# Cross-attention in a fused transformer layer: alternating the banks of turned probabilities, and regrouping who evicts them and when they are summed

## The chip, the cores and the metric

The kernel runs on one core of one Trainium2 chip. The metric is the device time of one execution in microseconds, lower is better. TensorE (PE) does matmuls and transposes into PSUM, VectorE (DVE) and ScalarE (ACT) read PSUM, GpSimd (POOL) works in SBUF alone, and SyncE (SP) starts the transfers.

## The reference

The layer is x + cross-attention(layernorm(x)), then x + causal attention with rotary positions, then x + a gated feed-forward with four-bit weights. Only the cross-attention matters here. There are 512 query rows (4 batches of 128, taken as one sequence), 8192 context rows (4 x 2048), 16 heads of 64:

```
q, k, v -> 8-bit grids (q, k per row; v per column over all 8192 rows)
attn = softmax(q @ k.T)                          # per head: 512 x 8192
s = max(attn) / 255 ; attn = round(attn / s) * s # unsigned, per row
out = attn @ v                                   # 512 x 64 per head
```

The program writes exp(score + bias) with a bias such that the row's largest value is 255, rounded to a 16-bit integer; so no second pass quantises the probabilities. The division by the row's sum comes last, on the 64 output columns.

## The kernel before, in words

The stage is `attend_quantised`. Its work comes in 64 **units**, one for each head and tile of 128 query rows (4 tiles per head). A unit is 128 x 8192 scores in 8 **chunks** of 1024, and it passes through the engines thus:

- PE (`scores`, L838): two matmuls of 512 columns per chunk into one of two PSUM buffers (`at_score`).
- DVE (`copy`, L957): copies the chunk from PSUM to `at_sc` in SBUF and takes its row maximum; after the eighth, `find_max` and `make_bias` (L962, L969).
- ACT (`exps`, L1055): two exponentials of 4096 columns, called e=0 and e=1 here. They write 16-bit probabilities in place, over the first quarter and the third quarter of `at_sc` (over score chunks 0 and 1, and 4 and 5).
- The first 4096 probabilities are turned by a DMA (`dma_start_transpose`, SP) into `at_probt_dma`. The other 4096 are turned by PE, in four **turned chunks** k = 0 to 3 of 8 transposes each (`turns`, L853), into one of two PSUM banks of `at_turn`, from which DVE or ACT evicts them to `at_probt` (`turned_out`: L975 on DVE, L1062 on ACT).
- PE (`sums`, L863, and `dma_sums`, L875): the products with v, accumulated per unit in `at_outp`. After the fourth unit of a head DVE multiplies with the inverse sums (`output`, L989) and POOL moves the result out.

The order of work is written out by hand. All engines go through the same loop of **slots**, one for each unit n, and each slot has 8 **steps** c = 0 to 7. At step c of slot n PE computes the scores and DVE makes the copy of the chunk that stands two steps on: `ORDER = (2, 3, 6, 7, 4, 0, 1, 5)` gives the chunk by position, so steps 0 to 5 hold positions 2 to 7 of unit n+1, steps 6 and 7 positions 0 and 1 of unit n+2. Step 5 is therefore the last copy of unit n+1, of score chunk 5. Behind the scores of each step PE does a piece of the finishing of unit n-1 (`finish_slot`): transposes, sums. Each engine works strictly in its program order, and they are tied by these waits:

- the scores of a step wait until the copy two before has ended (`copied`), since they go into its buffer;
- a copy waits for its scores (`filled`) and until what stands in its place in `at_sc` has been read: the copy of chunk 4 for turned chunks 0 and 1 of the unit two back, the copy of chunk 5 (step 5) for all four turned chunks of it, chunks 0 and 1 for the DMA.

```python
                elif c in (4, 5):
                    dve.wait_ge(turned, TURNED0 + 4 * (h - 2) + 2 * (c - 4) + 2)
```

(c is the score chunk here.) The unit two back from the one that is copied at step 5 of slot n is unit n-1, the one that `finish_slot` handles in the same slot.

- ACT's order is e=0 of unit n, three evictions of unit n-1, e=1 of unit n.
- `dma_sums` waits for the quantised values of its head (`v_quantised`, POOL L803).

Of the kernel before, what the change touches and what calls it, by code (L numbers as in the profile page):

```python
# [19 lines left out]
U16 = mybir.dt.uint16  # L20
# [4 lines left out]
T = B * S // P  # L25
HEADS, HD = 16, 64
# [640 lines left out]
def attend_quantised(chip, q_t, exp_scale, heads, v_scale, col, twice, o, ident32, ident16, x_d, x, stores):  # L667
# [7 lines left out]
    nc = chip.nc  # L675
    SLOTS = 2 * T
    SC = 1024
    CH = NKV // SC
    GB = SC // P
# [3 lines left out]
    LN_TOP = float(np.log(255.0))  # L683

    ORDER = (2, 3, 6, 7, 4, 0, 1, 5)
    BANK = (0, 1, 1, 0)
    QUARTERS = ((1, 3), (2, 0))
    vmax = v_scale[:, 1, :]
    vs_turned, vs_step, vs_reduced = chip.sem("vs_turned"), chip.sem("vs_steps"), chip.sem("vs_reduced")
# [5 lines left out]
    turned, out_v, out_s = chip.sem("at_turned"), chip.sem("at_out_vector"), chip.sem("at_out_scalar")  # L695
    summed, dma_summed = chip.sem("at_summed"), chip.sem("at_dma_summed")
# [5 lines left out]
    COPIED0, EXP0, TURNED0, DMA0, OUT0, SUMMED0, DSUM0, INV0, TAKEN0, MOVED0 = 2, 4, 8, 16, 1, 4, 2, 4, 2, 2  # L702
    with ExitStack() as ctx:
# [18 lines left out]
        probt = [chip.sb(ctx, f"at_probt{k}", [P, GB, P], F16) for k in range(4)]  # L722
# [101 lines left out]
        def _(pe):  # L824
# [17 lines left out]
            def turns(g, n, k):  # L842

                if k == 0:
                    pe.wait_ge(exp_done, EXP0 + 2 * g + 2)
                    pe.wait_ge(out_s, OUT0 + 3 * g)
                elif k == 2:
                    pe.wait_ge(out_v, g + 1)
                elif k == 3:
                    pe.wait_ge(out_s, OUT0 + 3 * g + 1)  # L850
                for b in range(GB):
                    at = k * SC + b * P
                    last = nc.tensor.transpose(turn[BANK[k]][:, b, :], prob[n % 2][1][:, at:at + P].bitcast(F16),  # L853
                                               ident16[:])
                last.then_inc(turned, 1)

            def sums(g, n, k):
                if k == 1:
                    pe.wait_ge(out_v, g + 1)
                else:  # L860
                    pe.wait_ge(out_s, OUT0 + 3 * g + (1, None, 2, 3)[k])
                for b in range(GB):
                    last = nc.tensor.matmul(outp[n // T][:, n % T, :], probt[k][:, b, :], v_int[n // T][:, EC // P + k * GB + b, :],  # L863
                                            start=False, stop=False)
                last.then_inc(summed, 1)

            def dma_sums(i, g, n, half):
                if half == 0:
                    if n % T == 0:
                        head = 2 * i + n // T  # L870
                        pe.wait_ge(v_quantised, head + 1)
                        pe.wait_ge(o_taken, TAKEN0 + head + 1 - 2)
                    pe.wait_ge(dma_turned[n % 2], DMA0 + 16 * (i * (SLOTS // 2) + n // 2 + 1))
                for b in range(half * 2 * GB, (half + 1) * 2 * GB):
                    last = nc.tensor.matmul(outp[n // T][:, n % T, :], probt_dma[n % 2][:, b, :], v_int[n // T][:, b, :],  # L875
                                            start=(b == 0), stop=(b == 4 * GB - 1))
                if half == 1:
                    last.then_inc(dma_summed, 1)

# [7 lines left out]
            def finish_slot(i, n, c):  # L887

                ii, m = (i, n - 1) if n else (i - 1, SLOTS - 1)
                g = i * SLOTS + n - 1  # L890
                if c == 0:
                    turns(g, m, 0)
                    turns(g, m, 1)
                elif c == 2:
                    turns(g, m, 2)
                elif c == 3:
                    dma_sums(ii, g, m, 0)
                elif c == 4:
                    turns(g, m, 3)
                elif c == 5:  # L900
                    sums(g, m, 0)
                    sums(g, m, 1)
                elif c == 6:
                    sums(g, m, 2)
                    sums(g, m, 3)
                elif c == 7:
                    dma_sums(ii, g, m, 1)

            def body(i, first, last):
# [25 lines left out]
                body(i, i == 0, i == PAIRS - 1)  # L935
            for c in range(CH):
                finish_slot(PAIRS, 0, c)

        @block.vector
        def _(dve):  # L940
# [29 lines left out]
                                        ALU.mult, ALU.add).then_inc(bias_ready, 1)  # L970

            def turned_out(g):
                dve.wait_ge(turned, TURNED0 + 4 * g + 2)
                dve.wait_ge(summed, SUMMED0 + 4 * (g - 1) + 2)
                nc.vector.tensor_copy(probt[1][:].bitcast(U16), turn[BANK[1]][:].bitcast(U16)).then_inc(out_v, 1)  # L975

            def total_sum(head, j):
                dve.wait_ge(exp_done, EXP0 + 2 * T * (head + 1))
# [5 lines left out]

            def output(head, j):
                dve.wait_ge(inv_step, INV0 + 2 * head + 2)
                dve.wait_ge(dma_summed, DSUM0 + T * (head + 1))
                dve.wait_ge(o_moved, MOVED0 + head + 1 - 2)
                nc.vector.tensor_tensor(o_pair[j][:], outp[j], inv[j][:].unsqueeze(2).to_broadcast((P, T, HD)),  # L989
                                        ALU.mult).then_inc(o_taken, 1)  # L990

            def body(i, first, last):
                for n in range(SLOTS):
                    g = i * SLOTS + n
                    for c in range(CH):
                        ahead, pos = (n + 1, c + AHEAD) if c + AHEAD < CH else (n + 2, c + AHEAD - CH)
                        if not (last and ahead >= SLOTS):
                            copy(i, ahead, pos)

                        if c == 1 and not (first and n == 0):  # L1000
                            turned_out(i * SLOTS + n - 1)
                        done = None if n % T > 1 or first and n < 2 else 2 * i - 1 + n // T
                        j = (n // T + 1) % 2
                        if done is not None and n % T == 0 and c == 5:
                            total_sum(done, j)
                        if done is not None and n % T == 0 and c == 6:
                            inverse(done, j)
                        if done is not None and n % T == 1 and c == 0:
                            output(done, j)
                        if c == 5 and not (last and ahead >= SLOTS):  # L1010
                            find_max(i * SLOTS + ahead, ahead)
                            make_bias(i * SLOTS + ahead, ahead)
# [27 lines left out]
        def _(act):  # L1040
# [23 lines left out]
            def body(i, first, last):  # L1064
                for n in range(SLOTS):
                    g = i * SLOTS + n
                    exps(i, g, n, 0)
                    if not (first and n == 0):
                        for k in (0, 2, 3):
                            turned_out(g - 1, k)  # L1070
                    exps(i, g, n, 1)

            each_pair(act, body)
            for k in (0, 2, 3):
                turned_out(HEADS * T - 1, k)
            act.wait_ge(out_s, OUT0 + 3 * HEADS * T)
    chip.loads += 1
# [774 lines left out]
```

## Time and profile before

| | us |
|---|---|
| median of 3 runs | 2849.79 (2849.28 to 2851.23) |
| the profiled execution | 2849.09 |
| its span, first to last instruction | 2847.3 |
| PE busy | 2580.7 (91%) |
| DVE busy | 1833.1 (64%) |
| ACT busy | 1041.4 (37%) |
| POOL busy | 554.3 (19%) |
| projection of keys and values, before the stage | to about 1417 |
| cross-attention stage (`attend_quantised`) | about 1417 to 2145 |

The span is what the trace covers; the profiled execution's own time is 1.8 us more. A row of the timeline gives the start, the duration, the engine with its line, the operation, output<-input, and in brackets the idle time of that engine before it with what ended it. Consecutive instructions of one kind are merged (x8, x16). PEld rows are the weight loads of PE, which run beside its matmuls. A matmul's end is modelled, so intervals on PE are best read from start to start.

### The profile page before, as it was taken

How to read it: one execution, taken by the hardware profiler on the slowest of the kernel's cores; microseconds unless marked ns; L12 is line 12 of the kernel's file. 1: busy time of each engine (PE TensorE's matmuls, PEld its weight loads, DVE VectorE, ACT ScalarE, POOL GpSimd, SP SyncE). 2: the span in 40 equal slices, each digit the busy share in tenths (PEclk: the TensorE clock that was granted, in tenths of full speed). 3: DMA queues.
4: the chain of work that ended last, by engine and by line, in shares of the span. 5: the costliest groups of instructions: out<-in, count | busy, mean ns of one | idle time of the engine just before them, and what ended most of it. 6: DMA issues, size and time to landing. Idle time of an engine off the chain costs nothing. (4 is left out here: it accounts for less than half of the span.)

```text
span 2847.3 us, 42128 instructions
## 1 busy us (share of the span) xinstructions
PE 2580.7 (91%) x16680; PEld 1315.8 (46%) x16680; DVE 1833.1 (64%) x2736; ACT 1041.4 (37%) x929; POOL 554.3 (19%) x206
## 2 busy tenths in 40 slices
PE   6999999999999999999967777777777999999998
PEld 3444444444444444444434444444444448544443
DVE  5855555555555555555488999999983434667673
ACT  3111111111111111111278999999992215311100
POOL 0500000000000000000055664654631280100100
PEclk9999999999999999999999999999998995899999
DMA  6233443443344344334377889788865214000000
GB/s 244 59 101 99 118 103 87 112 110 89 95 125 109 75 110 119 93 91 118 93 183 185 187 199 207 182 197 206 187 134 209 89 60 76 1 16 1 15 4 30
DMA packets 557198, 321.52 MB, mean 113 GB/s; under 512 B 401953, under 2 KB 533281, under 8 KB 552353
## 3 DMA queue, kind: packets, MB, share of 16 engines
q1 hardware_dynamic: 557088, 319.91, 44.2%
q8 instruction: 87, 1.43, 0.2%
q14 instruction: 23, 0.18, 0.0%
HBM read 149.95 MB, written 69.21 MB: 77 GB/s over the span
## 5 line engine op out<-in xcount | busy, mean ns | idle before, releaser
L502 PE MATMUL kv_acc<-kv_whi,kv_xthi 128*128 128x512 f16 x2048 | 777.4, 380 | 5.3 <-DVE kv_xtlo L558 5.3
L502 PE MATMUL kv_acc<-kv_wlo,kv_xthi 128*128 128x512 f16 x2048 | 777.4, 380 | 0.0
L502 PE MATMUL kv_acc<-kv_whi,kv_xtlo 128*128 128x512 f16 x2048 | 777.2, 379 | 0.0
L957 DVE TENSOR_SCALAR_CACHE_REDUCE at_sc<-at_score 128x1024 f32<-128x1024 f32 x512 | 609.7, 1220 | 26.0 <-PE at_score L838 21.6
L1055 ACT ACTIVATE at_sc<-at_sc,at_bias,at_qs 128x4096 uint16<-128x4096 f32 x128 | 484.8, 3791 | 0.9 <-DVE at_bias L969 0.9
L545 ACT ACTIVATE kv_parts<-kv_key 128x1024 f16<-128x1024 f32 x64 | 67.6, 1057 | 863.5 <-DVE kv_key L583 863.5
L502 PEld LDWEIGHTS kv_acc<-kv_whi,kv_xthi 128*128 128x128 f16 x2048 | 200.6, 98 | 247.9 <-DVE kv_xtlo L558 5.8
L502 PEld LDWEIGHTS kv_acc<-kv_whi,kv_xtlo 128*128 128x128 f16 x2048 | 200.7, 98 | 242.4 <-issue 1.4
L502 PEld LDWEIGHTS kv_acc<-kv_wlo,kv_xthi 128*128 128x128 f16 x2048 | 200.6, 98 | 241.9 <-issue 1.1
L564 DVE SCALAR_TENSOR_TENSOR kv_key<-kv_acc,kv_bias 128x512 f32<-128x512 f32 x128 | 88.5, 691 | 339.7 <-PE kv_acc L502 339.7
L853 PE MATMUL at_turn<-ident,at_sc 128*128 128x128 f16 x2048 | 150.4, 223 | 122.2 <-DVE at_probt L975 91.8
L783 POOL MEMSET at_magic<- 128x1 f32 x1 | 0.1, 98 | 1293.5 <-POOLq L405 1293.5
L853 PEld LDWEIGHTS at_turn<-ident,at_sc 128*128 128x128 f16 x2048 | 122.9, 99 | 199.4 <-DVE at_probt L975 122.9
L1062 ACT ACTIVATE at_probt<-at_turn 128x1024 uint16<-128x1024 uint16 x192 | 188.6, 1015 | 39.9 <-PE at_turn L853 39.9
L798 POOL TENSOR_TENSOR at_v_raw<-at_v_raw,at_vi 128x4096 f32<-128x4096 f32 x16 | 142.5, 8907 | 221.5 <-DMA at_v_raw<-values 221.5
L838 PE MATMUL at_score<-x,at_q 128*128 128x512 f16 x512 | 154.8, 391 | 30.5 <-DVE at_sc L957 26.9
L595 DVE SCALAR_TENSOR_TENSOR kv_val<-kv_acc,kv_bias 128x512 f32<-128x512 f32 x128 | 88.0, 688 | 143.7 <-PE kv_acc L502 140.0
L838 PE MATMUL at_score<-at_kt,at_q 128*128 128x512 f16 x512 | 150.7, 384 | 24.0 <-DVE at_sc L957 20.2
L549 ACT ACTIVATE kv_vabs<-kv_val 128x1024 f32<-128x1024 f32 x64 | 67.6, 1056 | 270.3 <-DVE kv_val L595 270.3
L604 DVE TENSOR_TENSOR v_scale<-kv_vabs,v_scale 128x1024 f32<-128x1024 f32 x64 | 80.1, 1252 | 76.2 <-ACT kv_vabs L549 76.2
L327 PE MATMUL ps_acc<-wt_ring,space 128*128 128x512 f16 x576 | 124.5, 379 | 0.0
L1496 PE MATMUL ff_acc<-f_xthi,space 128*128 128x512 f16 x384 | 117.2, 385 | 1.4 <-DVE f_xtlo L1585 1.4
(203 smaller groups left out, 3125.8 us busy)
## 6 DMA issues: line engine op xcount, KB each, us to landing
kv_rows<-in_ctx SPq DMA_DIRECT2D x64, 512.0 KB, 7.9
keys_turned<-kv_kt SPq DMA_DIRECT2D x32, 1024.0 KB, 5.2
values<-kv_val SPq DMA_DIRECT2D x32, 1024.0 KB, 9.5
at_v_raw<-values SPq DMA_DIRECT2D x16, 2048.0 KB, 8.7
at_kt<-keys_turned SPq DMA_DIRECT2D x32, 512.0 KB, 5.2
x<-keys_turned SPq DMA_DIRECT2D x31, 512.0 KB, 5.1
wq_stage<-in_wkv SPq DMA_DIRECT2D x4, 2048.0 KB, 7.5
x<-in_x SPq DMA_DIRECT2D x2, 2048.0 KB, 8.2
```

The lines of the kernel that those rows point to most:

```text
L327: last = nc.tensor.matmul(acc[T * (n % 2) + t][:], a[:, k, tok], b[:, k, :], start=(k == 0 and q == 0), stop=(k == KD - 1 and q == 2))
L502: last = nc.tensor.matmul(acc[c][:], a[s][:, k, :], b[:, c, k, :], start=(k == 0 and q == 0), stop=(k == KD - 1 and q == 2))
L564: nc.vector.scalar_tensor_tensor(out=key[s][:, cols], in0=acc[c][:], scalar=UNSCALE, in1=bias[:, cols], op0=ALU.mult, op1=ALU.add).then_in ...
L595: nc.vector.scalar_tensor_tensor(out=val[:, h:h + HALF // HD, s, :], in0=acc[c][:].rearrange("p (h d) -> p h d", d=HD), scalar=UNSCALE, in ...
L604: nc.vector.tensor_tensor(vmax, vabs[:], vmax, ALU.max).then_inc(v_ready, 1)
L798: nc.gpsimd.tensor_tensor(v_raw, v_raw, vi_head[:].unsqueeze(1).to_broadcast((P, KVT, HD)), ALU.mult).then_inc(v_step, 1)
L838: last = nc.tensor.matmul(score[pos % 2][:, b * HALF:(b + 1) * HALF], q_pair[j][:, t * P:(t + 1) * P], kt[j][:, cols], start=True, stop=True)
L853: last = nc.tensor.transpose(turn[BANK[k]][:, b, :], prob[n % 2][1][:, at:at + P].bitcast(F16), ident16[:])
L957: nc.vector.tensor_scalar(sc[n % 2][:, c * SC:(c + 1) * SC], score[pos % 2][:], 1.0, None, ALU.mult, ALU.max, accum_out=part_max[n % 2][:, ...
L1055: nc.scalar.activation(prob[n % 2][e], sc[n % 2][:, e * EC:(e + 1) * EC], ACT.Exp, bias=bias[n % 2][:], scale=qs_pair[j][:, t:t + 1], accu ...
L1062: nc.scalar.activation(probt[k][:].bitcast(U16), turn[BANK[k]][:].bitcast(U16), ACT.Copy).then_inc(out_s, 1)
L1496: last = nc.tensor.matmul(acc[j][g][:], w[:, k, cols], v[:, k, :], start=(k == 0 and n == 0), stop=(k == WORD - 1 and n == 2))
```

## The change

Four things change, all in `attend_quantised`:

- `BANK` goes from (0, 1, 1, 0) to (0, 1, 0, 1): turned chunks 0 and 2 use the first bank, 1 and 3 the second.
- ACT evicts turned chunks 0, 1 and 2 (before: 0, 2 and 3), DVE evicts chunk 3 (before: 1), and does so at step 6 of the slot (before: step 1).
- PE's finishing work in a slot is placed anew: transposes of chunk 0 at step 0, of 1 at step 1, of 2 at step 4, of 3 at step 6 (before: 0 and 1 at step 0, 2 at step 2, 3 at step 4); the first half of `dma_sums` at step 2 (before 3); sums 0 and 1 at step 5, sum 2 at step 7 ahead of the second half of `dma_sums`, and sum 3 at step 0 of the next slot (before: 2 and 3 at step 6).
- `output` goes from step 0 to step 2 and waits for the sums instead of `dma_summed`.

The copy's own waits and the steps of scores and copies stay. The line numbers of the changed kernel are one or two higher.

```diff
--- before.py
+++ after.py
@@ -683,7 +683,7 @@
     LN_TOP = float(np.log(255.0))
 
     ORDER = (2, 3, 6, 7, 4, 0, 1, 5)
-    BANK = (0, 1, 1, 0)
+    BANK = (0, 1, 0, 1)
     QUARTERS = ((1, 3), (2, 0))
     vmax = v_scale[:, 1, :]
     vs_turned, vs_step, vs_reduced = chip.sem("vs_turned"), chip.sem("vs_steps"), chip.sem("vs_reduced")
@@ -844,10 +844,10 @@
                 if k == 0:
                     pe.wait_ge(exp_done, EXP0 + 2 * g + 2)
                     pe.wait_ge(out_s, OUT0 + 3 * g)
-                elif k == 2:
-                    pe.wait_ge(out_v, g + 1)
-                elif k == 3:
-                    pe.wait_ge(out_s, OUT0 + 3 * g + 1)
+                elif k == 1 and g:
+                    pe.wait_ge(out_v, g)
+                elif k > 1:
+                    pe.wait_ge(out_s, OUT0 + 3 * g + k - 1)
                 for b in range(GB):
                     at = k * SC + b * P
                     last = nc.tensor.transpose(turn[BANK[k]][:, b, :], prob[n % 2][1][:, at:at + P].bitcast(F16),
@@ -855,13 +855,13 @@
                 last.then_inc(turned, 1)
 
             def sums(g, n, k):
-                if k == 1:
+                if k == 3:
                     pe.wait_ge(out_v, g + 1)
                 else:
-                    pe.wait_ge(out_s, OUT0 + 3 * g + (1, None, 2, 3)[k])
+                    pe.wait_ge(out_s, OUT0 + 3 * g + k + 1)
                 for b in range(GB):
                     last = nc.tensor.matmul(outp[n // T][:, n % T, :], probt[k][:, b, :], v_int[n // T][:, EC // P + k * GB + b, :],
-                                            start=False, stop=False)
+                                            start=False, stop=(k == 3 and b == GB - 1))
                 last.then_inc(summed, 1)
 
             def dma_sums(i, g, n, half):
@@ -873,7 +873,7 @@
                     pe.wait_ge(dma_turned[n % 2], DMA0 + 16 * (i * (SLOTS // 2) + n // 2 + 1))
                 for b in range(half * 2 * GB, (half + 1) * 2 * GB):
                     last = nc.tensor.matmul(outp[n // T][:, n % T, :], probt_dma[n % 2][:, b, :], v_int[n // T][:, b, :],
-                                            start=(b == 0), stop=(b == 4 * GB - 1))
+                                            start=(b == 0), stop=False)
                 if half == 1:
                     last.then_inc(dma_summed, 1)
 
@@ -890,20 +890,21 @@
                 g = i * SLOTS + n - 1
                 if c == 0:
                     turns(g, m, 0)
+                    if g:
+                        sums(g - 1, (m - 1) % SLOTS, 3)
+                elif c == 1:
                     turns(g, m, 1)
                 elif c == 2:
-                    turns(g, m, 2)
-                elif c == 3:
                     dma_sums(ii, g, m, 0)
                 elif c == 4:
-                    turns(g, m, 3)
+                    turns(g, m, 2)
                 elif c == 5:
                     sums(g, m, 0)
                     sums(g, m, 1)
                 elif c == 6:
+                    turns(g, m, 3)
+                elif c == 7:
                     sums(g, m, 2)
-                    sums(g, m, 3)
-                elif c == 7:
                     dma_sums(ii, g, m, 1)
 
             def body(i, first, last):
@@ -935,6 +936,7 @@
                 body(i, i == 0, i == PAIRS - 1)
             for c in range(CH):
                 finish_slot(PAIRS, 0, c)
+            sums(HEADS * T - 1, SLOTS - 1, 3)
 
         @block.vector
         def _(dve):
@@ -970,9 +972,9 @@
                                         ALU.mult, ALU.add).then_inc(bias_ready, 1)
 
             def turned_out(g):
-                dve.wait_ge(turned, TURNED0 + 4 * g + 2)
-                dve.wait_ge(summed, SUMMED0 + 4 * (g - 1) + 2)
-                nc.vector.tensor_copy(probt[1][:].bitcast(U16), turn[BANK[1]][:].bitcast(U16)).then_inc(out_v, 1)
+                dve.wait_ge(turned, TURNED0 + 4 * g + 4)
+                dve.wait_ge(summed, SUMMED0 + 4 * (g - 1) + 4)
+                nc.vector.tensor_copy(probt[3][:].bitcast(U16), turn[BANK[3]][:].bitcast(U16)).then_inc(out_v, 1)
 
             def total_sum(head, j):
                 dve.wait_ge(exp_done, EXP0 + 2 * T * (head + 1))
@@ -984,7 +986,7 @@
 
             def output(head, j):
                 dve.wait_ge(inv_step, INV0 + 2 * head + 2)
-                dve.wait_ge(dma_summed, DSUM0 + T * (head + 1))
+                dve.wait_ge(summed, SUMMED0 + 4 * T * (head + 1))
                 dve.wait_ge(o_moved, MOVED0 + head + 1 - 2)
                 nc.vector.tensor_tensor(o_pair[j][:], outp[j], inv[j][:].unsqueeze(2).to_broadcast((P, T, HD)),
                                         ALU.mult).then_inc(o_taken, 1)
@@ -997,7 +999,7 @@
                         if not (last and ahead >= SLOTS):
                             copy(i, ahead, pos)
 
-                        if c == 1 and not (first and n == 0):
+                        if c == 6 and not (first and n == 0):
                             turned_out(i * SLOTS + n - 1)
                         done = None if n % T > 1 or first and n < 2 else 2 * i - 1 + n // T
                         j = (n // T + 1) % 2
@@ -1005,7 +1007,7 @@
                             total_sum(done, j)
                         if done is not None and n % T == 0 and c == 6:
                             inverse(done, j)
-                        if done is not None and n % T == 1 and c == 0:
+                        if done is not None and n % T == 1 and c == 2:
                             output(done, j)
                         if c == 5 and not (last and ahead >= SLOTS):
                             find_max(i * SLOTS + ahead, ahead)
@@ -1066,12 +1068,12 @@
                     g = i * SLOTS + n
                     exps(i, g, n, 0)
                     if not (first and n == 0):
-                        for k in (0, 2, 3):
+                        for k in range(3):
                             turned_out(g - 1, k)
                     exps(i, g, n, 1)
 
             each_pair(act, body)
-            for k in (0, 2, 3):
+            for k in range(3):
                 turned_out(HEADS * T - 1, k)
             act.wait_ge(out_s, OUT0 + 3 * HEADS * T)
     chip.loads += 1
```

On PE, in the middle of the stage, these are steps 4 and 5 of a slot before (L838 scores, L853 transposes of a turned chunk, L863 sums of one):

```order
L838 MATMUL at_score<-at_kt,at_q 128x512 [waits at_copied]
L838 MATMUL at_score<-at_kt,at_q 128x512
L853 MATMUL at_turn<-ident,at_sc 128x128 [waits at_out_scalar]
L853 MATMUL at_turn<-ident,at_sc 128x128 x7
L838 MATMUL at_score<-at_kt,at_q 128x512 [waits at_copied]
L838 MATMUL at_score<-at_kt,at_q 128x512
L863 MATMUL at_outp<-q_twice,at_probt 128x64 [waits at_out_scalar]
L863 MATMUL at_outp<-q_twice,at_probt 128x64 x7
L863 MATMUL at_outp<-q_twice,at_probt 128x64 [waits at_out_vector]
L863 MATMUL at_outp<-q_twice,at_probt 128x64 x7
```

Its transposes are those of turned chunk 3, the last of the unit. In the changed kernel steps 5 and 6 and the scores of step 7 read:

```order
L838 MATMUL at_score<-at_kt,at_q 128x512 [waits at_copied]
L838 MATMUL at_score<-at_kt,at_q 128x512
L863 MATMUL at_outp<-q_twice,at_probt 128x64 [waits at_out_scalar]
L863 MATMUL at_outp<-q_twice,at_probt 128x64 x7
L863 MATMUL at_outp<-q_twice,at_probt 128x64 [waits at_out_scalar]
L863 MATMUL at_outp<-q_twice,at_probt 128x64 x7
L838 MATMUL at_score<-at_kt,at_q 128x512 [waits at_copied]
L838 MATMUL at_score<-at_kt,at_q 128x512
L853 MATMUL at_turn<-ident,at_sc 128x128 [waits at_out_scalar]
L853 MATMUL at_turn<-ident,at_sc 128x128 x7
L838 MATMUL at_score<-at_kt,at_q 128x512 [waits at_copied]
L838 MATMUL at_score<-at_kt,at_q 128x512
```

The transposes of turned chunk 3 now stand behind the scores of step 6, two steps later, and behind sums 0 and 1.

On DVE a slot of a unit without head work read, before, from the bias of one unit to that of the next (L957 copies, L975 eviction of a turned chunk, L962 and L969 maximum and bias):

```order
L969 TENSOR_SCALAR at_bias<-at_nmax,at_qs 128x1 [waits at_bias_steps]
L957 TENSOR_SCALAR at_sc,at_pmax<-at_score 128x1024 [waits at_filled,at_exp] x4
L975 COPY at_probt<-at_turn 128x1024 [waits at_summed,at_turned]
L957 TENSOR_SCALAR at_sc,at_pmax<-at_score 128x1024 [waits at_filled,at_turned]
L957 TENSOR_SCALAR at_sc,at_pmax<-at_score 128x1024 [waits at_filled,at_dma_turned1] x2
L957 TENSOR_SCALAR at_sc,at_pmax<-at_score 128x1024 [waits at_filled,at_turned]
L962 TENSOR_REDUCE at_nmax<-at_pmax 128x1 [waits at_copied]
```

In the changed kernel the same stretch is:

```order
L971 TENSOR_SCALAR at_bias<-at_nmax,at_qs 128x1 [waits at_bias_steps]
L959 TENSOR_SCALAR at_sc,at_pmax<-at_score 128x1024 [waits at_filled,at_exp]
L977 COPY at_probt<-at_turn 128x1024 [waits at_summed,at_turned]
L959 TENSOR_SCALAR at_sc,at_pmax<-at_score 128x1024 [waits at_filled,at_exp] x3
L959 TENSOR_SCALAR at_sc,at_pmax<-at_score 128x1024 [waits at_filled,at_turned]
L959 TENSOR_SCALAR at_sc,at_pmax<-at_score 128x1024 [waits at_filled,at_dma_turned1] x2
L959 TENSOR_SCALAR at_sc,at_pmax<-at_score 128x1024 [waits at_filled,at_turned]
L964 TENSOR_REDUCE at_nmax<-at_pmax 128x1 [waits at_copied]
```

The eviction moved from behind the fourth copy to behind the first (step 6), and the last copy before the maximum still waits for `at_turned`.

## Rows read from the trace of the kernel before

**Rows 1.** Busy time by stretch, steady part of the cross-attention: busy us (count) of each engine, PEclk, DMA share, GB/s

```profile
1800.00:1900.00 100.00, 75.88 (x1029) 47.51 (x1030) 97.69 (x185) 96.41 (x66) 51.13 (x21) 1.00 0.84 198
```

**Rows 2.** Groups of instructions, 1400 to 2100 us: line, engine, operation, shapes, count | busy, mean | idle before

```profile
L957 DVE TENSOR_SCALAR_CACHE_REDUCE at_sc<-at_score 128x1024 f32<-128x1024 f32 x495 | 589.6, 1220 | 25.5 <-PE at_score L838 21.2 <-issue 0.4
L1055 ACT ACTIVATE at_sc<-at_sc,at_bias,at_qs 128x4096 uint16<-128x4096 f32 x122 | 462.1, 3791 | 0.9 <-DVE at_bias L969 0.9
```

**Rows 3.** Timeline, one unit round the chain of waits: start us, duration us, engine, line, operation

```profile
2103.69 3.79 ACT L1055 ACTIVATE at_sc<-at_sc,at_bias,at_qs 128x4096 uint16<-128x4096 f32 x1
...
2103.85 1.07 PE L853 MATMUL at_turn<-ident,at_sc 128*128 128x128 f16 x16 [0.34 <-ACT at_sc L1055]
...
2105.47 1.23 DVE L957 TENSOR_SCALAR_CACHE_REDUCE at_sc<-at_score 128x1024 f32<-128x1024 f32 x1
...
2106.62 0.69 DVE L975 COPY at_probt<-at_turn 128x1024 uint16<-128x1024 uint16 x1
...
2107.37 0.62 PE L853 MATMUL at_turn<-ident,at_sc 128*128 128x128 f16 x8 [1.51 <-DVE at_probt L975]
...
2107.82 0.59 PE L838 MATMUL at_score<-at_kt,at_q 128*128 128x512 f16 x2
...
2108.72 0.60 PE L838 MATMUL at_score<-at_kt,at_q 128*128 128x512 f16 x2
...
2109.15 0.61 PE L853 MATMUL at_turn<-ident,at_sc 128*128 128x128 f16 x8
...
2109.80 1.02 ACT L1062 ACTIVATE at_probt<-at_turn 128x1024 uint16<-128x1024 uint16 x1 [0.40 <-PE at_turn L853]
...
2110.72 3.79 ACT L1055 ACTIVATE at_sc<-at_sc,at_bias,at_qs 128x4096 uint16<-128x4096 f32 x1
...
2114.51 3.79 ACT L1055 ACTIVATE at_sc<-at_sc,at_bias,at_qs 128x4096 uint16<-128x4096 f32 x1
```

**Rows 4.** Timeline, the same unit, VectorE's copies and what follows them

```profile
2107.23 1.22 DVE L957 TENSOR_SCALAR_CACHE_REDUCE at_sc<-at_score 128x1024 f32<-128x1024 f32 x1
...
2109.70 1.22 DVE L957 TENSOR_SCALAR_CACHE_REDUCE at_sc<-at_score 128x1024 f32<-128x1024 f32 x1
...
2110.84 1.22 DVE L957 TENSOR_SCALAR_CACHE_REDUCE at_sc<-at_score 128x1024 f32<-128x1024 f32 x1
...
2110.98 0.60 PE L838 MATMUL at_score<-at_kt,at_q 128*128 128x512 f16 x2
...
2112.43 1.21 DVE L957 TENSOR_SCALAR_CACHE_REDUCE at_sc<-at_score 128x1024 f32<-128x1024 f32 x1
```

**Rows 5.** Timeline, the one output multiplication of a head

```profile
2105.11 0.42 DVE L989 TENSOR_TENSOR at_o<-at_outp,at_inv 128x256 f32<-128x256 f32 x1
```

**Rows 6.** Timeline, second wait on quantised values, 1501 to 1517 us

```profile
1501.71 1.03 PE L875 MATMUL at_outp<-q_twice,at_probt_dma 128*128 128x64 f16 x16 [3.89 <-POOL q_twice L803]
...
1502.55 1.04 PE L838 MATMUL at_score<-at_kt,at_q 128*128 128x512 f16 x2
...
1503.72 1.22 DVE L957 TENSOR_SCALAR_CACHE_REDUCE at_sc<-at_score 128x1024 f32<-128x1024 f32 x1 [4.54 <-PE at_score L838]
...
1505.43 1.23 DVE L957 TENSOR_SCALAR_CACHE_REDUCE at_sc<-at_score 128x1024 f32<-128x1024 f32 x1 [0.47 <-PE at_score L838]
...
1516.34 1.22 DVE L957 TENSOR_SCALAR_CACHE_REDUCE at_sc<-at_score 128x1024 f32<-128x1024 f32 x1
```

**Rows 7.** Timeline, the last copy, the last units and the last output

```profile
2121.66 1.22 DVE L957 TENSOR_SCALAR_CACHE_REDUCE at_sc<-at_score 128x1024 f32<-128x1024 f32 x1
...
2125.32 3.79 ACT L1055 ACTIVATE at_sc<-at_sc,at_bias,at_qs 128x4096 uint16<-128x4096 f32 x1
...
2127.33 1.04 PE L853 MATMUL at_turn<-ident,at_sc 128*128 128x128 f16 x8 [0.79 <-DVE at_probt L975]
...
2143.36 0.42 DVE L989 TENSOR_TENSOR at_o<-at_outp,at_inv 128x256 f32<-128x256 f32 x1 [5.19 <-PE at_outp L875]
```

**Rows 8.** Busy time by stretch, after the last copies

```profile
2130.00:2140.00 10.00, 6.73 (x100) 6.41 (x101) 0.94 (x3) 7.84 (x7) 0.00 (x0) 0.67 0.99 249
```

## The prediction

> **What bounds the kernel now.** I read the busy time by stretch first, to see which engines are full in the stage that changes; then the groups of instructions, to see what they wait for; then the timeline of one unit, from release to release, until it closed on itself. The rest of the kernel (projections, causal attention, feed-forward) is untouched.
>
> In the steady part DVE is busy 97.7 us of 100, ACT 96.4, PE 75.9, at a granted clock of 1.00 [rows 1]. Two engines are nearly full, so neither alone is the bound. The groups say what is left: DVE's copies, 1.22 us each, have waited 21.2 us in all for scores, and ACT's exponentials, 3.79 us each, for almost nothing [rows 2]. The copy at step 5 starts at 1516.34 in one slot and at 2121.66 56 slots later [rows 6, 7], so a slot takes **10.81 us**.
>
> What sets the 10.81 is a ring through three engines [rows 3]. ACT ends e=1 at 2103.69; PE turns chunks 0 and 1 (from 2103.85) and only then can do the scores of step 1; DVE copies them (2105.47) and evicts turned chunk 1 (2106.62); that frees the bank for turned chunk 2 (2107.37); scores, DMA sums and scores follow, then turned chunk 3 (2109.15), which ACT awaits 0.40 us (2109.80); e=1 starts at 2110.72 and ends at 2114.51. That is 10.82 us, one slot. The reader should see that the 0.40 on ACT and the late start of step 1's copy are the slack of a ring, not of one engine.
>
> **What the change removes.** The DVE eviction leaves this ring: turned chunks 1 and 2 no longer wait for it within the slot, and turning 0 alone at step 0 lets the scores of step 1 go earlier. If nothing else bound, the slot would fall to the larger of two sums. ACT: 2 x 3.79 + 3 x 0.92 (2109.80 to 2110.72) = 10.34 us. DVE: last copy to the next unit's first 1.59 (2110.84 to 2112.43 [rows 4]), that copy 1.14, the eviction 0.61 (2106.62 [rows 3] to 2107.23 [rows 4]), six copy intervals of 1.15 (2105.47 to 2106.62), and the output multiplication, 0.36 until the next copy (2105.11 [rows 5] to 2105.47), once in four: 0.09. That is 1.59 + 1.14 + 0.61 + 6.90 + 0.09 = 10.33 us. ACT still has three evictions and DVE one, so no engine's work changes.
>
> **What it adds.** The last copy of a unit (step 5, chunk 5 of `at_sc`) must wait until all four turned chunks of the unit two back have been made, because it overwrites their source. Before, turned chunk 3 was made at step 4 of PE; DVE had it one whole copy ahead (2109.15 against a copy that starts at 2110.84). Now it stands at step 6 of PE, behind that step's scores, and these wait for the end of DVE's step 4 copy. PE does not pass a blocked step with a later one: at 2107.37 scores that DVE had freed at about 2106.7 came out behind the blocked transposes, at 2107.82 [rows 3]. So DVE at step 5 waits for something that can only begin when its own step 4 has ended. Step by step, from the start of the step 4 copy: 1.28 until the scores of step 6 start (2109.70 to 2110.98 [rows 4]), 0.43 until transposes behind scores start (2108.72 to 2109.15 [rows 3]), and 0.65 until who awaits them starts (2109.15 to 2109.80). DVE's reaction is not in a row of this kind; the transposes' own 0.61 bounds the last term from below, and I allow 0.77 above; I take 0.67, near to what ACT shows. Sum 2.38 us where a copy interval had 1.14: **a new wait of 1.24 us per slot** on DVE (bounds 1.18 to 1.34).
>
> The DVE sum becomes 10.33 - 1.15 (its sixth interval) + 2.38 = 11.56 us, and it is now the longest. Against 10.81: **+0.75 us per slot**.
>
> **What lies beside it.** I laid the other steps against that slot, counted from the start X of a step 5 copy. Copies of steps 6, 7, 0, 1, 2 then start at X+1.59, 3.34, 4.49, 5.64, 6.79. PE at step 0 has scores, turned chunk 0 and the old sum 3 (0.43 + 0.45 (2107.37 to 2107.82 [rows 3]) + about 0.3), from X+2.87 to 4.1; the next scores are free to start at 4.62 only. Step 7 with sum 2 and 16 more products ends before step 0's scores may start. So neither costs anything; without that cover step 7 would cost up to 0.3. Turned chunk 2 stands behind the scores of step 4 (X+8.07), starts at 8.50 and lets ACT evict at 9.15, so e=1 starts at 10.07 and e=0 of the next unit at X+13.86, which is 2.39 after the next X of 11.47 (a slot without output). ACT before it was 3.67 behind (2110.84 [rows 4] to 2114.51 [rows 3]). ACT is thus idle about 1.1 us a slot, at its third eviction, and costs nothing. The DMA turn is needed a step earlier by PE (step 2), but its source is ready since the slot before; POOL and SP get more time per slot.
>
> **Start and end.** Twice at the start PE waits for POOL's quantised values. At the second time PE was idle 3.89 us and DVE 4.54 us [rows 6], so the few slower slots before it (at most 4 x 0.75) are swallowed. Behind it one more step is now queued after the DMA sums. I take the release about 0.45 later (the load of those values is tied to unit 2's e=0, which moves by one scores step): 1502.16; scores of step 3 at +0.84 (1501.71 to 1502.55, the same gap), its copy at +1.17 (1502.55 to 1503.72), step 4's at +1.15, step 5's at +2.38: 1507.7 against 1505.43, so **+2.3 us** (bounds 0.5 and 4). From 1505.43 to 2121.66 stand 57 slots in 616.2 us; 57 x 11.56 = 658.9: **+42.7 us**. At the end ACT stands 1.3 us less behind DVE, **-1.3**; of the last unit's turning and summing up to the output at 2143.36 [rows 7] I take **-0.5** (DVE's eviction is shorter than ACT's; bounds -1.5 and +1).
>
> Sum: 2.3 + 42.7 - 1.3 - 0.5 = +43.2 us on the profiled execution's 2849.09, 2892.3; the median of the runs is 0.7 above that execution, so I forecast **2893 us**, slower by 1.5%.
>
> **The rivals.**
>
> *The clock falls.* PE will be idle more: 75.9 x 10.81 / 11.56 = 71%. [...] PE's work in a slot is 8 x 0.43 + 4 x 0.45 + 4 x 0.47 = 7.1 us (0.47: 16 products, from 2107.82 to 2108.72 less a scores step). [...] Against it: in the steady part the clock is 1.00 although PE already idled up to 1.51 us at a time [rows 3], and the new gaps, at most about 1.4 us, are no longer. [...] Chance 0.05.
>
> *Faster: DVE does not wait.* If turned chunk 3 were made at least one copy interval (1.15 us) before DVE reaches step 5, the ring before would be gone with nothing in its place, and a slot would fall to 10.34 us: (10.81 - 10.34) x 57 = 27 us less, 2822 us. It is decided at one place, the order on PE of turned chunk 3 and the scores of step 6. For it speaks only that the ring is real and does get cut. Against it the program order of both engines. Chance 0.05.
>
> *No difference.* The wait is there but smaller, at most 0.59 us, or 0.10 net: the time stays within 0.2% (5.7 us, about what a measurement of this kernel can tell from none). That needs scores and transposes in half the time that they take now. Chance 0.04.
>
> **How the numbers follow.** The forecast's case has 0.86, the clock 0.05, faster 0.05, no difference 0.04. Within the forecast's case the per-slot bounds give 57 x (-0.06 to +0.10), -3.4 to +5.7, start and end -2.8 to +3.2, and as much again for a slot whose terms overlap otherwise than in the one that I read: 2880 to 2910. The other cases lie outside, 0.14 in all, within the 0.2 that may be left out. Slower by over 0.2%: 0.86 + 0.05 = 0.91.
>
> **What would show it.** Right: slots 11.5 to 11.6 us apart; before every step 5 copy about 1.2 us of DVE idle, ended by PE's transposes; 1.1 us of ACT idle before its third eviction, also ended by transposes; PE no longer waiting for the DVE eviction; DVE busy about 91 of 100 us, clock 1.00. Wrong: that idle under 0.6 us, a slot under 10.9, or a granted clock below 1 in the steady part.

## The result, and the profile after

The changed kernel took 2903.93 us (median of 4 runs, 2902.11 to 2906.14), the kernel before beside it 2849.53 (2849.25 to 2851.23): a ratio of 1.019, with a 95% interval of 1.0172 to 1.0208. It is 54 us slower; the forecast said 43 us, 2893, with a range of 2880 to 2910. The profiled execution of the changed kernel took 2905.25 us, its span is 2903.5.

The busy time by stretch of the changed kernel, steady part (columns as in [rows 1]):

```profile
1500.00:1600.00 100.00, 71.99 (x952) 45.58 (x952) 86.75 (x165) 86.84 (x60) 52.93 (x22) 1.00 0.77 178
...
2000.00:2100.00 100.00, 75.22 (x935) 48.69 (x936) 86.82 (x165) 87.80 (x58) 54.04 (x18) 0.93 0.76 178
```

DVE went from 97.7 us of 100 to 87, ACT from 96.4 to 88, for the same work. PE's clock is no longer 1.00 everywhere: it is 0.93 in the later stretch, and between 0.95 and 1.00 in those between.

The waits of the changed kernel (engine and line, what was waited for, us in total, times, longest):

```profile
ACT at_probt L1064 <- PE at_turn L853: 96.3, 65, 9.4
...
DVE at_sc L959 <- PE at_turn L853: 76.9, 62, 1.3
```

DVE's copies wait 62 times for transposes, 1.24 us each: once for each unit that has another one two units before it. Before, they waited for scores, 21.2 us in all [rows 2]. PE's waits for the DVE eviction, 1.51 us in the slot of [rows 3], are gone.

The timeline of one slot in the middle of the stage, steps 4 to 6:

```profile
1810.89 1.22 DVE L959 TENSOR_SCALAR_CACHE_REDUCE at_sc<-at_score 128x1024 f32<-128x1024 f32 x1
...
1811.06 1.02 ACT L1064 ACTIVATE at_probt<-at_turn 128x1024 uint16<-128x1024 uint16 x1 [1.77 <-PE at_turn L853]
...
1812.18 0.61 PE L838 MATMUL at_score<-x,at_q 128*128 128x512 f16 x2
...
1812.62 0.61 PE L853 MATMUL at_turn<-ident,at_sc 128*128 128x128 f16 x8
...
1813.38 1.23 DVE L959 TENSOR_SCALAR_CACHE_REDUCE at_sc<-at_score 128x1024 f32<-128x1024 f32 x1 [1.26 <-PE at_turn L853]
...
1814.84 0.21 DVE L971 TENSOR_SCALAR at_bias<-at_nmax,at_qs 128x1 f32<-128x1 f32 x1
...
1815.07 1.22 DVE L959 TENSOR_SCALAR_CACHE_REDUCE at_sc<-at_score 128x1024 f32<-128x1024 f32 x1
...
1815.76 3.79 ACT L1057 ACTIVATE at_sc<-at_sc,at_bias,at_qs 128x4096 uint16<-128x4096 f32 x1
```

Read it against [rows 3, 4]. The eviction at 1811.06 is ACT's third of the slot. The step 4 copy starts at 1810.89, the scores of step 6 1.29 later, the transposes of turned chunk 3 0.44 behind them, and only then the step 5 copy, 2.49 after step 4's. ACT's e=0 starts 2.38 behind step 5's copy (forecast 2.39). Two distances are longer than forecast: from transposes to copy 0.76 us instead of 0.67, and from step 5 to step 6 1.69 instead of the 1.59 of [rows 4]; 0.23 of it lies between the starts of the bias and the copy.

The same places early in the stage, in slot 5 of the same execution:

```profile
1504.24 1.22 DVE L959 TENSOR_SCALAR_CACHE_REDUCE at_sc<-at_score 128x1024 f32<-128x1024 f32 x1
...
1505.97 0.61 PE L853 MATMUL at_turn<-ident,at_sc 128*128 128x128 f16 x8
...
1506.62 1.22 DVE L959 TENSOR_SCALAR_CACHE_REDUCE at_sc<-at_score 128x1024 f32<-128x1024 f32 x1 [1.15 <-PE at_turn L853]
...
1508.08 0.21 DVE L971 TENSOR_SCALAR at_bias<-at_nmax,at_qs 128x1 f32<-128x1 f32 x1
...
1508.21 1.21 DVE L959 TENSOR_SCALAR_CACHE_REDUCE at_sc<-at_score 128x1024 f32<-128x1024 f32 x1
```

Here they are 0.65, 0.13 and 1.59, and step 4 to step 5 takes 2.38, what was forecast. The distances between biases over the whole stage say which slots are which: in slots of the first and the last pair of heads 11.43 us (without a head's extra work), in the six pairs between them 11.64. Those 48 slots are the ones of DVE's loop: `each_pair` writes the first and the last pair out and runs the six between them under `Fori(1, PAIRS - 1)`. There the pair i is the loop's variable, and what a wait has to reach is written with it (`filled` at `h * CH + pos + 1`, with `h = i * SLOTS + n`). The expectations below put the 0.21 us down to **register work** for that arithmetic; the traces have no row for it, and that it is the cause was the author's assumption. What the rows show are the distances.

The kernel before has the same loop, and the same 0.1 us behind the bias in it. The slot of [rows 3, 4] comes from its last pair, which is written out. In a slot from its middle pairs the copy stands 0.22 us behind the bias and not 0.13. (The other lines are the transposes of chunks 0 and 1 with the step 1 copy, and those of chunk 3 with ACT's eviction; the last experiment needs them.)

```profile
1699.96 1.22 DVE L957 TENSOR_SCALAR_CACHE_REDUCE at_sc<-at_score 128x1024 f32<-128x1024 f32 x1
...
1701.42 0.21 DVE L969 TENSOR_SCALAR at_bias<-at_nmax,at_qs 128x1 f32<-128x1 f32 x1
1701.64 1.23 DVE L957 TENSOR_SCALAR_CACHE_REDUCE at_sc<-at_score 128x1024 f32<-128x1024 f32 x1
...
1703.94 1.07 PE L853 MATMUL at_turn<-ident,at_sc 128*128 128x128 f16 x16 [0.41 <-ACT at_sc L1055]
...
1705.48 1.23 DVE L957 TENSOR_SCALAR_CACHE_REDUCE at_sc<-at_score 128x1024 f32<-128x1024 f32 x1 [0.19 <-PE at_score L838]
...
1709.16 0.61 PE L853 MATMUL at_turn<-ident,at_sc 128*128 128x128 f16 x8
...
1709.89 1.02 ACT L1062 ACTIVATE at_probt<-at_turn 128x1024 uint16<-128x1024 uint16 x1 [0.39 <-PE at_turn L853]
```

There the slots are 10.80 us all the same, 10.81 outside the loop: the time is set by the ring through ACT, not by DVE.

The end, against [rows 7]:

```profile
2178.79 1.23 DVE L959 TENSOR_SCALAR_CACHE_REDUCE at_sc<-at_score 128x1024 f32<-128x1024 f32 x1 [0.47 <-PE at_turn L853]
...
2198.66 0.42 DVE L991 TENSOR_TENSOR at_o<-at_outp,at_inv 128x256 f32<-128x256 f32 x1 [0.28 <-PE at_outp L863]
```

From the last copy to the last output it is 19.87 us; before it was 21.70.

### The profile page after: what moved, and what is told of

Its sections match the earlier page's. It is cut to its first block and busy times, and to the rows that moved or that the text cites. A ratio compares the mean times of both kernels' runs of the same rounds, so it can differ in the third digit from the quotient of the medians.

```text
span 2903.5 us, 42128 instructions
## 1 busy us (share of the span) xinstructions
PE 2606.9 (90%) x16680; PEld 1337.6 (46%) x16680; DVE 1826.6 (63%) x2736; ACT 1042.1 (36%) x929; POOL 556.4 (19%) x206
## 5 line engine op out<-in xcount | busy, mean ns | idle before, releaser
L959 DVE TENSOR_SCALAR_CACHE_REDUCE at_sc<-at_score 128x1024 f32<-128x1024 f32 x512 | 602.5, 1219 | 90.7 <-PE at_turn L853 76.9
L838 PE MATMUL at_score<-x,at_q 128*128 128x512 f16 x512 | 163.1, 403 | 97.3 <-DVE at_sc L959 89.9
L838 PE MATMUL at_score<-at_kt,at_q 128*128 128x512 f16 x512 | 157.7, 391 | 99.6 <-DVE at_sc L959 91.0
L1064 ACT ACTIVATE at_probt<-at_turn 128x1024 uint16<-128x1024 uint16 x192 | 188.9, 1015 | 96.6 <-PE at_turn L853 96.3
L853 PEld LDWEIGHTS at_turn<-ident,at_sc 128*128 128x128 f16 x2048 | 146.0, 103 | 73.2 <-issue 12.7
L853 PE MATMUL at_turn<-ident,at_sc 128*128 128x128 f16 x2048 | 167.5, 228 | 7.2 <-ACT at_sc L1057 4.8
```

What stands on the lines that cost most here:

```text
L838: last = nc.tensor.matmul(score[pos % 2][:, b * HALF:(b + 1) * HALF], q_pair[j][:, t * P:(t + 1) * P], kt[j][:, cols], start=True, stop=True)
L959: nc.vector.tensor_scalar(sc[n % 2][:, c * SC:(c + 1) * SC], score[pos % 2][:], 1.0, None, ALU.mult, ALU.max, accum_out=part_max[n % 2][:, ...
L1064: nc.scalar.activation(probt[k][:].bitcast(U16), turn[BANK[k]][:].bitcast(U16), ACT.Copy).then_inc(out_s, 1)
```

## The experiments

The theory was the prediction's: the loss is one wait, DVE at step 5 for the transposes that stand behind step 6's scores, and its price is the way through scores and transposes. A second part came from the profile after: the 0.21 us by which a slot in DVE's loop is longer, put down to register work. Rivals were that the regrouping itself costs (who evicts, where sums stand), that only the lateness of chunk 3 counts and not what it stands behind, and that the 0.21 us has another origin.

**Turned chunk 3 at step 5.** The changed kernel with one call moved:

```diff
                 elif c == 5:
+                    turns(g, m, 3)
                     sums(g, m, 0)
                     sums(g, m, 1)
                 elif c == 6:
-                    turns(g, m, 3)
```

> The changed kernel with one piece moved: the transposes of turned chunk 3 stand at PE's step 5, behind that step's scores and ahead of sums 0 and 1, instead of at step 6. Theory (the loss is DVE's wait for turned chunk 3 at step 5, nothing else): the transposes are ready 2.36 us after the start of the step 3 copy where two copy intervals are 2.30, so the 1.26 us of DVE idle falls under 0.2, a slot falls from 11.8 to 10.4 to 10.6 us, and the time to about 2836 us (2830 to 2843), below the kernel before. Rival (the regrouping of evictions or the new placing of the sums costs by itself, as ACT now has to end its second eviction before chunk 3 can be turned): the wait stays above 0.6 us or turns up at ACT, and the time stays above 2875.

Measured: 2834.49 us (2832.39 to 2836.78, 5 runs), ratio to the kernel before 0.9948 (0.9935 to 0.9962). This is what the theory expected. The place of one call is worth 69 us, and with it moved the change is a gain of 15 us. The regrouping does not cost by itself. The timeline of VectorE, step 4, step 5, the bias, and the next unit's step 5:

```profile
1801.27 1.22 DVE L958 TENSOR_SCALAR_CACHE_REDUCE at_sc<-at_score 128x1024 f32<-128x1024 f32 x1
...
1802.61 1.23 DVE L958 TENSOR_SCALAR_CACHE_REDUCE at_sc<-at_score 128x1024 f32<-128x1024 f32 x1
...
1813.11 1.23 DVE L958 TENSOR_SCALAR_CACHE_REDUCE at_sc<-at_score 128x1024 f32<-128x1024 f32 x1
```

Step 4 to step 5 is 1.34 us (1.15 without any wait), a slot 10.50. In the written-out pairs they are 1.23 and 10.28: DVE still waits 0.08 us for the transposes, and the loop adds its 0.2. The busy time by stretch shows both engines full again, ACT too:

```profile
1800.00:1900.00 100.00, 79.70 (x1062) 48.83 (x1063) 98.17 (x187) 97.94 (x67) 52.73 (x22) 1.00 0.90 207
```

**Turned chunk 3 ahead of step 6's scores.** At step 6 `finish_slot` is called before `scores`:

```diff
                         if not (last and ahead >= SLOTS):
...
+                            if c == 6 and not (first and n == 0):
+                                finish_slot(i, n, c)
                             scores(i * SLOTS + ahead, ahead, pos)
+                            if c == 6:
+                                continue
```

> The changed kernel with the transposes of turned chunk 3 ahead of the scores of step 6 instead of behind them, so that they no longer wait for the end of the step 4 copy, but still stand behind sums 0 and 1. Theory (the wait is the sum of scores' release, scores and transposes): ready at about step 3 copy + 1.28 + 0.43 + 0.47 + 0.65 = 2.83 us against 2.30 without wait, so DVE idles about 0.55 us there, a slot of about 11.0 to 11.1 us, time about 2860 to 2868. Rival (what matters is only that chunk 3 is turned two steps late, in whatever order): no better than the changed kernel, 2895 to 2906.

Measured: 2861.87 us (one run). The timeline:

```profile
1804.52 1.22 DVE L963 TENSOR_SCALAR_CACHE_REDUCE at_sc<-at_score 128x1024 f32<-128x1024 f32 x1
...
1805.57 0.61 PE L853 MATMUL at_turn<-ident,at_sc 128*128 128x128 f16 x8
...
1806.33 1.23 DVE L963 TENSOR_SCALAR_CACHE_REDUCE at_sc<-at_score 128x1024 f32<-128x1024 f32 x1 [0.58 <-PE at_turn L853]
```

DVE idles 0.58 us where 0.55 was expected, and slots without head work are 10.96 us apart. So the order against one pair of matmuls decides 42 us. The other 27 of the 69 go with its place behind sums 0 and 1.

**Turned chunk 3 at step 6 in the kernel before.** Banks and evictions are as before; sum 3, which needs the chunk, goes to step 7:

```diff
-                elif c == 4:
-                    turns(g, m, 3)
                 elif c == 5:
...
                 elif c == 6:
+                    turns(g, m, 3)
                     sums(g, m, 2)
-                    sums(g, m, 3)
                 elif c == 7:
+                    sums(g, m, 3)
```

> The kernel before with the transposes of turned chunk 3 at step 6 (and sum 3 at step 7), banks and evictions as before. Theory (the place of chunk 3 alone makes the wait, whoever evicts): DVE again waits at step 5 for transposes behind the scores of step 6, and here the late transposes lie in the ring through ACT too: they start 2.26 us later than before (2111.41 against 2109.15 in the unit shown), so a slot of 12.8 to 13.1 us and about 2965 to 2980 us. Rival (the wait needs the new banks and evictions): DVE's idle at step 5 stays under 0.3 us and the time under 2870.

Measured: 2982.98 us (one run), 3 above the expected interval. DVE waits for the transposes as in the changed kernel, and ACT much longer:

```profile
1810.81 1.02 ACT L1061 ACTIVATE at_probt<-at_turn 128x1024 uint16<-128x1024 uint16 x1 [2.57 <-PE at_turn L853]
1810.85 1.23 DVE L956 TENSOR_SCALAR_CACHE_REDUCE at_sc<-at_score 128x1024 f32<-128x1024 f32 x1 [1.26 <-PE at_turn L853]
```

The wait of 1.26 us belongs to the place of the call alone, whoever evicts. Here it costs more, about 13.0 us a slot, since the late transposes also lie in the ring through ACT: its evictions wait 174.0 us for transposes over the stage (39.9 before), and DVE's copies wait 52.3 us for ACT's exponentials, which they did not before. In the new order DVE evicts chunk 3, and that keeps it out of ACT's way. The stretch below bears on the clock:

```profile
1600.00:1700.00 100.00, 63.17 (x866) 39.12 (x866) 81.23 (x153) 79.14 (x54) 49.16 (x16) 1.00 0.72 168
```

**DVE's middle pairs written out.** In the changed kernel

```diff
-            each_pair(dve, body)
+            for i in range(PAIRS):
+                body(i, i == 0, i == PAIRS - 1)
             turned_out(HEADS * T - 1)
```

> The changed kernel with DVE's six middle pairs of heads written out instead of looped, so that its waits are against constants and no register work stands between them. Theory (since DVE runs out of queued work at step 5, its register work, one addition per wait, is exposed: slots in the loop are 0.21 us longer than the same slots in the written-out first and last pairs): slots of 11.43 and 11.82 all through, 48 x 0.21 = 10 us less, about 2894 us. Rival (the 0.21 us comes from something else in the middle of the stage, transfers or GpSimd's work beside it): no difference within 2 us, 2902 to 2906.

Measured: 2888.95 us (2887.57 to 2889.13, 4 runs), ratio to before 1.0136 (1.0121 to 1.0152). The timeline at the same two places:

```profile
1806.68 0.61 PE L853 MATMUL at_turn<-ident,at_sc 128*128 128x128 f16 x8
1807.33 1.23 DVE L959 TENSOR_SCALAR_CACHE_REDUCE at_sc<-at_score 128x1024 f32<-128x1024 f32 x1 [1.15 <-PE at_turn L853]
...
1808.79 0.21 DVE L971 TENSOR_SCALAR at_bias<-at_nmax,at_qs 128x1 f32<-128x1 f32 x1
1808.92 1.22 DVE L959 TENSOR_SCALAR_CACHE_REDUCE at_sc<-at_score 128x1024 f32<-128x1024 f32 x1
```

0.65 and 0.13 again, in the middle of the stage, and slots of 11.43 nearly all through. So the 0.21 us belongs to DVE's loop, as expected, and makes 10 us. The edit takes away two things together, the loop and the arithmetic with its variable in the waits, and what in them takes the time is not shown; the loop comes round once in 8 slots, and the 0.21 is in every slot (11.64 against 11.43). The gain is 15, though: 5 us more than expected. In this execution the clock was 1.00 in every stretch of the steady part:

```profile
1600.00:1700.00 100.00, 73.25 (x970) 46.25 (x970) 89.87 (x174) 90.36 (x62) 49.38 (x16) 1.00 0.78 191
```

In the profiled execution of the changed kernel eleven slots are 0.34 to 0.47 us longer than their like, 4.6 us together. They are the very slots in which the granted clock fell (0.86 over such a slot); in the 45 other slots between 1508 and 2169 us it is 1.00. The four runs of the changed kernel say the same: 2902.11 and 2902.62 us at a mean clock of 0.969, 2905.25 and 2906.14 at 0.965 and 0.964. Over these 56 slots the two profiled executions differ by 14.2 us: 10.2 of the loop and 4.6 of the clock, less 0.6 in four slots that are longer with DVE written out. The remaining 2 us lie behind them.

**Both: chunk 3 at step 5, DVE written out.**

> The kernel with turned chunk 3 at step 5, and DVE's middle pairs written out. With chunk 3 at step 5 alone, slots in the loop took 10.50 us and the same slots in the written-out pairs 10.28. Theory (DVE is now the engine that sets the slot, so each 0.1 us of its register work behind a wait counts): 10.28 all through, 48 x 0.21 = 10 us less than 2834.5, about 2824.5 us (2821 to 2828). Rival (ACT, at 98.4 of 100 us busy, becomes the bound as soon as DVE gains): less than 4 us gained, 2831 or more.

Measured, as the theory expected: 2824.89 us (2823.98 to 2826.37, 4 runs), ratio 0.9911 (0.9896 to 0.9926): 25 us faster than the kernel before and 79 faster than the changed one, the best of this study. Slots without head work are 10.28 us in the loop's place too. The busy time shows that little is left there:

```profile
1800.00:1900.00 100.00, 81.82 (x1071) 49.12 (x1071) 99.41 (x189) 99.37 (x70) 57.91 (x17) 1.00 0.89 202
```

**The kernel before, DVE written out.** The same edit as above on the kernel before.

> The kernel before with DVE's middle pairs written out, banks, evictions and order as before. Theory (register work costs only where DVE is what the others wait for; before, slots in the loop and outside it both took 10.8 us): no difference, within 1.5 us of the kernel before. Rival (the register work lies in the ring, behind the scores of step 1 and the eviction): 0.1 to 0.2 us a slot, 5 to 10 us faster, 2840 to 2845.

Measured: 2854.35 us (2851.93 to 2855.5, 11 runs), ratio 1.0014 (1.0005 to 1.0023): neither. It is 4 us slower. The expected absence of a gain holds, so what the loop adds behind the bias (0.22 against 0.13 us) was indeed covered before; but the middle slots are 10.89 us where they were 10.80. The same two distances of the ring as in the middle slot of the kernel before:

```profile
1934.10 1.07 PE L853 MATMUL at_turn<-ident,at_sc 128*128 128x128 f16 x16 [0.42 <-ACT at_sc L1056]
...
1935.73 1.23 DVE L957 TENSOR_SCALAR_CACHE_REDUCE at_sc<-at_score 128x1024 f32<-128x1024 f32 x1
...
1939.41 0.61 PE L853 MATMUL at_turn<-ident,at_sc 128*128 128x128 f16 x8
...
1940.14 1.02 ACT L1063 ACTIVATE at_probt<-at_turn 128x1024 uint16<-128x1024 uint16 x1 [0.49 <-PE at_turn L853]
```

From the transposes of chunk 3 to ACT's eviction it is 0.73 us in both kernels (1709.16 to 1709.89, 1939.41 to 1940.14). It is 0.65 only in the written-out pairs, as in [rows 3]: in ACT's own loop, which this edit does not touch, the eviction comes 0.08 later. What the edit changed is the other distance, from the transposes of chunks 0 and 1 to DVE's copy of step 1: 1.54 us in DVE's loop (1703.94 to 1705.48), 1.63 written out, in the middle as at the ends. So in the kernel before the loop made the ring 0.08 longer at ACT and 0.09 shorter at DVE, and writing DVE out took away only the second: 48 x 0.08 to 0.09 is the 4 us. Why DVE's step 1 copy comes earlier in the loop stays open.

## Why the prediction was right, and where its terms were off

The profiled execution rose by 56.2 us (2849.09 to 2905.25), the sum said 43.2. The mechanism was right; the size was 13 us short, and there the range was lucky: the bounds of its own terms end at +8.9 on 2893, 2902, and 2904 lies inside only because as much again was added for what had not been read. One of its signs of being wrong, a clock below 1 in the steady part, did appear. Point by point:

- **The ring and what is cut from it: right.** With the new wait nearly taken away, the same regrouping runs in 10.28 us a slot outside the loop, where the forecast's two sums were 10.33 and 10.34. In the loop it takes 10.50, so the kernel gains 15 us and not the 27 of the faster rival; with DVE written out it gains 25. That rival's condition, chunk 3 earlier on PE, was met but for 0.08 to 0.19 us by moving one call, and that it was unmet in the changed kernel is the whole of the loss.
- **The new wait: right in place and size.** 1.26 and 1.15 us in the slots shown, 76.9 us over 62 units, forecast 1.24. The chain 1.28 + 0.43 + 0.67 measured 1.29 + 0.44 + 0.65 in slots outside the loop, 2.38 us as forecast.
- **The slot: 11.56 forecast, 11.79 measured** (from the step 5 copy at 1506.62 to that at 2178.79, 57 slots, 672.2 us against 658.9). Outside the loop it was right: 11.43 plus 0.47 per head for output and inverse, over four slots 0.12, is 11.55. The terms that were too small are two in "The DVE sum becomes 10.33 - 1.15 (its sixth interval) + 2.38". The 1.59 inside the 10.33 was read in the last pair, which is written out; in the loop of the kernel before it was already 1.68 (1699.96 to 1701.64), and cost nothing only because the ring through ACT set the slot. And the 0.67 within the 2.38 is 0.76 in the loop. Together 0.21 us over 48 slots, 10.1 us. The falls of the clock add 4.6, and the last of the 57 slots took 10.75 us, 0.8 less than its like.
- **Start and end.** The start was forecast too dear by half: step 5's copy in slot 5 came 1.2 us later than before, not 2.3. The release was at 1501.89, not 1502.16, and PE's clock behind it was 1.00 (0.70 in the kernel before, both over 1502 to 1508 us), so the next scores followed in 0.48 us, not 0.84, and their copy in 0.72, not 1.17. The end gave 1.8 us (21.70 to 19.87), as forecast.
- **The clock rival: partly true, 4.6 us.** I gave it 0.05, as a case outside the range. What a stage at a low clock throughout would cost no run shows. The clock did fall, to means of 0.93 to 0.98 over 100 us, for part of a slot eleven times, and each fall costs 0.34 to 0.47 us. In the one from 1804.25 to 1807.21 us it was 0.50, and the two matmuls of a scores step spanned 1.04 us instead of 0.60. The argument by idle share does not explain it: the kernel before with chunk 3 at step 6 has PE busy 63 us of 100 and a clock of 1.00, with DVE written out the changed kernel has 73 and 1.00, and the changed kernel itself 8.5 us of a slot of 11.64, also 73 of 100, where its clock is 1.00 (the 75 in its later stretch, at 0.93, contains matmuls as slow as those). Nor does the length of the pauses alone: PE's longest in each slot is 1.44 us in the changed kernel and 1.33 with DVE written out, but up to 1.47 in the loop with chunk 3 at step 6 in the kernel before, and 1.59 in the kernel before with DVE written out, both at 1.00. So the clock went down and up in one of these kernels and not in two others whose longest pauses are longer. What tells them apart stays open.
- **ACT.** Forecast idle at the third eviction 1.1 us, measured 1.77 in the slot shown, in which the clock fell (0.86 from 1801.28 to 1813.38 us), and 96.3 us over the stage with 9.4 of it at the start: about 1.4 a slot. It cost nothing, as said. DVE is busy 87 of 100 us, where 91 was forecast.

The sum 1.2 + 55.9 - 1.8 (start, slots, end) is 55.3 of the 56.2; the last 0.9 lies behind the stage.

## What to carry to other kernels

When a piece of work moves in one engine's hand-written order, list what waits for it elsewhere. Ask of each waiter whether the instructions that the piece now stands behind wait for that same engine: if so a ring of two engines closes there, and its price is read from the rows of before as release + work ahead + its own work (here 2.38 us, as forecast and as measured outside the loop). Cutting one ring pays only if the same edit does not close another that takes longer; here the place of one call cost 69 us and hid a gain of 15. And where a program writes out the first and last passes of a loop, read the rows in the middle, inside the loop: a cost that another ring covers there, as the 0.1 us behind each bias was, counts in every pass once this engine sets the time (in the changed kernel the 0.21 us a slot made 10 us).

## What was not expected of the hardware

- In the program's `Fori` loops DVE and ACT started later behind some waits than in the same code written out: DVE 0.76 against 0.65 us from transposes to its step 5 copy and 0.22 against 0.13 behind the bias, ACT 0.73 against 0.65 from transposes to its eviction. Copies that follow each other without a wait stand 1.15 us apart in both. In the program the step 5 copy and ACT's eviction have a second wait behind the one that holds them, and the step 1 copy has none; that this is what decides was not tested.
- Writing out DVE's loop made the kernel before 0.14% slower, since its step 1 copy had come 0.09 us sooner in the loop.
- PE's clock fell (to 0.93 over 2000 to 2100 us) in a kernel whose PE was busy 73 us of 100, and stayed at 1.00 in one where it was busy 63, with pauses of the same length (up to 1.44 and, in the loop, 1.47 us).
